# U of the first pairs gathered sooner, the first channel product behind the row sums, Q on 64 columns, n3's diagonal sooner, bias chunks 2 and 3 on VectorE

## The edit

- TensorE: the Q products write 64 columns instead of a doubled 128 (VectorE doubles them as it reads). The first channel product comes behind the row sums that `v_done` reports.
- ScalarE: `gather_u` for pairs 0 and 1 comes ahead of `n13_high(2)`, `w2_high` and `x_high(1)`; the low half of U has a semaphore of its own.
- VectorE: the diagonal of n3 comes ahead of the list of R rows. Chunks 2 and 3 of beta are multiplied and added here (`part_of_beta`), ahead of `n13_low(1)`. `evacuate_l(0, 0)` moves from ahead of `v_pick` to behind `picks()` in pair 0.
- GpSimd: adds VectorE's part to the sum, and the remaining chunks move up: 6 and 7 in pair 0, none in pair 1.

```diff
@@ TensorE
-                        last = nc.tensor.matmul(
-                            bank[m][:, 0:128], wpt_sb[:, k, cols(m)],
-                            bwt_sb[:, k, :].rearrange("p (o n) -> p o n", o=1).to_broadcast([128, 2, E1 * RK]),
-                            start=(k == 0), stop=(k == KT - 1))
+                        last = nc.tensor.matmul(bank[m][:, 0:E1 * RK], wpt_sb[:, k, cols(m)], bwt_sb[:, k, :],
+                                                start=(k == 0), stop=(k == KT - 1))
...
             pe.wait_ge(u_f_ready, KT)
-            channel_products(0, 0, 0)
             pe.wait_ge(pg_f_ready, 2)
             accumulate(bank[4][:, 0:RANKS], lambda k: ones[:, :], lambda k: pg_f[:, k, :]).then_inc(v_done, 1)
+            channel_products(0, 0, 0)
@@ ScalarE
             n13_high(1)
-            w2_high(0, 0)
-            n13_high(2)
-            x_high(1, 1, 1)
-            act.wait_ge(u_table_ready, 3 * KT)
+            act.wait_ge(u_table_ready, 2 * KT)
+            act.wait_ge(u_hi_ready, KT)
+            act.wait_ge(u_low_ready, KT)
             gather_u(first_combos[0], 0, 0)
             gather_u(first_combos[1], 1, 1)
+            n13_high(2)
+            w2_high(0, 0)
+            x_high(1, 1, 1)
             n13_high(3)
@@ VectorE
+            dve.wait_ge(loaded["w3t"], 16)
+            for k in range(KT):
+                diag = slice(128 * k, 128 * k + 128)
+                nc.vector.tensor_tensor(n3_sb[:, k, diag], n3_sb[:, k, diag], ident[:, :], ALU.add).then_inc(n3_ready, 1)
...
-            dve.wait_ge(loaded["w3t"], 16)
-            for k in range(KT):
-                diag = slice(128 * k, 128 * k + 128)
-                nc.vector.tensor_tensor(n3_sb[:, k, diag], n3_sb[:, k, diag], ident[:, :], ALU.add).then_inc(n3_ready, 1)
...
+            def part_of_beta():
+                dve.wait_ge(bias_gathered, 16)
+                dve.wait_ge(w2_plus_i, 1)
+                dve.wait_ge(u_low_ready, KT)
+                rows = C // CHUNKS
+                for i, chunk in enumerate((2, 3)):
+                    nc.vector.tensor_tensor(
+                        beta_part[i].rearrange("p (i o) -> p i o", o=C),
+                        w2_rows[:, chunk * rows * C:(chunk + 1) * rows * C].rearrange("p (i o) -> p i o", o=C),
+                        bias_rows[:, chunk * rows:(chunk + 1) * rows].rearrange("p (i o) -> p i o", o=1).to_broadcast([B, rows, C]),
+                        ALU.mult).then_inc(beta_part_step, 1)
+                dve.wait_ge(beta_part_step, 2)
+                nc.vector.tensor_tensor(beta_part[0], beta_part[0], beta_part[1], ALU.add).then_inc(beta_part_step, 1)
...
             x_low(0, 0)
+            part_of_beta()
+            n13_low(1)
+            n13_low(2)
             w2_low(0, 0)
-            n13_low(1)
             x_low(1, 1)
-            n13_low(2)
             n13_low(3)
             z_sum(0, 0)
-            dve.wait_ge(zeroed, 1)
-            evacuate_l(0, 0)
...
                     if isinstance(h, int) and t == 0:
                         picks()
+                        dve.wait_ge(zeroed, 1)
+                        evacuate_l(0, 0)
                         x_low(2, 2)
@@ GpSimd
-            multiply_add(2)
-            multiply_add(3)
+            add_part()
+            multiply_add(4, 2)
...
             z_mask(0, 0)
-            multiply_add(4)
+            multiply_add(5, 3)
...
                     if isinstance(h, int) and t == 0:
-                        multiply_add(5)
-                        multiply_add(6)
-                    if isinstance(h, int) and t == 1:
-                        multiply_add(7)
+                        multiply_add(6, 4)
+                        multiply_add(7, 5)
```

More of the change, by code:

```diff
@@ L23 @@
 CHUNKS = 8
+BETA_STEPS = (1, 2, 5, 7, 9, 11)
 f32, f32r, i32 = mybir.dt.float32, mybir.dt.float32r, mybir.dt.int32
@@ L170, in build @@
         u_f = s_sb
+        beta_part = [s_sb[i][:, :] for i in range(2)]
         qa_hi, qa_lo = g_all[:, 1, 0, :], g_all[:, 1, 1, :]
@@ L204, in build @@
         pg_done, pg_f_ready, p_hi_ready, p_ready = sem("pg_done"), sem("pg_f_ready"), sem("p_hi_ready"), sem("p_ready")
-        u_table_ready = sem("u_table_ready")
+        u_table_ready, u_low_ready = sem("u_table_ready"), sem("u_low_ready")
         v_done, v_ready, own_a_ready = sem("v_done"), sem("v_ready"), sem("own_a_ready")
@@ L209, in build @@
         beta_step, beta_ready = sem("beta_step"), sem("beta_ready")
+        beta_part_step = sem("beta_part_step")
         beta_turned, beta_cols_ready = sem("beta_turned"), sem("beta_cols_ready")
@@ L660, in _ @@
                     q_sb[:, m, :, :].rearrange("p c (e r) -> p c e r", e=E1),
-                    bank[m][:, 0:128].rearrange("p (c e r) -> p c e r", e=E1, r=RK),
+                    bank[m][:, 0:E1 * RK].rearrange("p (o e r) -> p o e r", o=1, e=E1).to_broadcast([128, 2, E1, RK]),
                     scale1_sb[:, :].rearrange("p (o e i) -> p o e i", o=1, i=1).to_broadcast([128, 2, E1, RK]), ALU.mult
@@ L792, in _ @@
                 hi, lo = (u_table[:, :, m, hl, RK:RB].rearrange("p (a e) r -> p e a r", e=E1) for hl in range(2))
-                minus_hi(lo, u_f[m][:, :].rearrange("p (e a r) -> p e a r", e=E1, r=RK), hi).then_inc(u_table_ready, 1)
+                minus_hi(lo, u_f[m][:, :].rearrange("p (e a r) -> p e a r", e=E1, r=RK), hi).then_inc(u_low_ready, 1)
             x_low(0, 0)
+            part_of_beta()
+            n13_low(1)
+            n13_low(2)
             w2_low(0, 0)
-            n13_low(1)
             x_low(1, 1)
-            n13_low(2)
             n13_low(3)
             z_sum(0, 0)
-            dve.wait_ge(zeroed, 1)
-            evacuate_l(0, 0)
             dve.wait_ge(v_done, 1)
@@ L825, in fold_beta @@
                 for i, half in enumerate((256, 128)):
-                    dve.wait_ge(beta_step, 2 * CHUNKS - 1 + i)
+                    dve.wait_ge(beta_step, BETA_STEPS[-1] + 1 + i)
                     nc.vector.tensor_tensor(beta_sum[:, 0:half], beta_sum[:, 0:half], beta_sum[:, half:2 * half], ALU.add
                                             ).then_inc(beta_step, 1)
-                dve.wait_ge(beta_step, 2 * CHUNKS + 1)
+                dve.wait_ge(beta_step, BETA_STEPS[-1] + 3)
                 for copy in range(2):
@@ L911, in _, with multiply @@
                                          bass.IndirectOffsetOnAxis(ap=cond_at, axis=0)).then_inc(w2_gathered, 16)
-            def multiply(chunk):
+            def multiply(chunk, use):
                 rows = C // CHUNKS
-                target = beta_sum[:, :] if chunk == 0 else beta_prod[:, chunk % 2, :]
+                target = beta_sum[:, :] if use == 0 else beta_prod[:, use % 2, :]
                 nc.gpsimd.tensor_tensor(
@@ L920, in multiply, with multiply_add, add_part @@
                     ALU.mult).then_inc(beta_step, 1)
[L922 to L927, removed]
+            def multiply_add(chunk, use):
+                multiply(chunk, use)
+                if use:
+                    pool.wait_ge(beta_step, BETA_STEPS[use])
+                    nc.gpsimd.tensor_tensor(beta_sum[:, :], beta_sum[:, :], beta_prod[:, use % 2, :], ALU.add).then_inc(beta_step, 1)
+            def add_part():
+                pool.wait_ge(beta_part_step, 3)
+                pool.wait_ge(beta_step, BETA_STEPS[1] + 1)
+                nc.gpsimd.tensor_tensor(beta_sum[:, :], beta_sum[:, :], beta_part[0], ALU.add).then_inc(beta_step, 1)
             def list_r(t, j):
@@ L942, in _ @@
             for chunk in range(2):
-                multiply_add(chunk)
+                multiply_add(chunk, chunk)
             pool.wait_ge(r_at_ready, GP)
```

## The program it belongs to

```python
x = x + einsum('bct,bcd->bdt', x, w0[subject]) + bias[subject][:, :, None]
x = x + x @ W_base.T + sc1 * (((x @ Wt.T) @ A1[e].T) @ B1[e].T) @ Wp.T      # e: 4 adapters, rank 16
x = x + einsum('bct,bcd->bdt', x, w2[condition])                             # 200 conditions
x = x + x @ W3.T + sc3 * (x @ A3[a].T) @ B3[a].T                             # a: 8 adapters, rank 16
```

## Baseline

| | us |
|---|---|
| time, median of 3 runs | 344.12 (344.01 to 344.61) |
| time of the profiled execution | 344.59 |
| its span | 342.5 |
| TensorE (PE) busy | 334.4 (98%) |
| VectorE (DVE) busy | 247.1 (72%) |
| ScalarE (ACT) busy | 229.4 (67%) |
| GpSimd (POOL) busy | 186.2 (54%) |
| TensorE busy in 29 to 40, 40 to 42, 42 to 50, 50 to 60 | 10.69, 1.86, 8.00, 10.00 |
| TensorE busy in 60 to 80 and in 80 to 342 | 18.90, 258.77 |

### Its profile

One profiled execution on the slowest core, in us unless ns is written; L12 is line 12 of the kernel. 1 busy time (PEld: TensorE's weight loads), 2 busy tenths in 40 slices (PEclk: granted clock), 3 DMA queues, 4 the chain that ended last, 5 costly groups with the idle time before them and its releaser, 6 DMA issues.

```text
span 342.5 us, 7616 instructions
## 1 busy us (share of the span) xinstructions
PE 334.4 (98%) x1587; PEld 269.7 (79%) x1587; DVE 247.1 (72%) x501; ACT 229.4 (67%) x636; POOL 186.2 (54%) x284
## 2 busy tenths in 40 slices
PE   7999999999999999999999999999999999999995
PEld 7845578678888888888888888888888888888884
DVE  2689598877677777777778777676777777777644
ACT  1149657867677777777776878676877777766640
POOL 1207899656556554556555555565555545565420
PEclk9999999999999999999999999999999999999999
DMA  7996874999888888988888897879788888886632
GB/s 200 414 407 164 194 282 97 265 312 284 261 240 246 264 211 262 248 251 242 251 238 256 229 266 236 235 248 260 235 238 260 220 270 232 253 239 198 185 123 93
DMA packets 53522, 82.28 MB, mean 240 GB/s; under 512 B 22513, under 2 KB 23026, under 8 KB 52866
## 3 DMA queue, kind: packets, MB, share of 16 engines
q1 hardware_dynamic: 47904, 62.81, 63.3%
q0 software_dynamic: 5296, 18.91, 17.8%
q10 hardware_dynamic: 306, 0.39, 0.4%
HBM read 62.16 MB, written 19.92 MB: 240 GB/s over the span
## 4 chain that ended last, share of the span: by engine, by line
PE 82%; DMA 9%; SPq 3%; DVE 2%; issue 1%; ACT 1%; DVEq 0%; ACTq 0%
PE bank L448 49%; PE bank L398 12%; PE bank L317 10%; PE bank L454 4%; PE bank L455 4%; DMA u_table<-wt 4%; PE bank L380 2%; DMA s_sb<-sum_batch 2%; DMA w_f<-w_batch 1%; DMA w_batch<-w_rows 1%; DMA sum_batch<-wbase_sb 1%; SPq L256 1%; SPq L251 1%; PE bank L428 1%; DVE x_hl L630 1%
## 5 line engine op out<-in xcount | busy, mean ns | idle before, releaser
L448 PE MATMUL bank<-n,x_hl 128*128 128x512 f32 x768 | 189.6, 395 | 0.0
L448 PEld LDWEIGHTS bank<-n,x_hl 128*128 128x128 f32 x768 | 140.0, 188 | 28.7
L954 POOL TENSOR_TENSOR zs<-zw 128x128 f32<-128x128 f32 x64 | 44.7, 699 | 107.1 <-DVE zw L776 106.9
L786 DVE SCALAR_TENSOR_TENSOR out_sb<-s_sb,beta_cols,bank 128x512 f32<-128x512 f32 x63 | 47.1, 747 | 60.2 <-issue 43.1
L933 POOL DMA_INDIRECT r_sb<-r_table,r_at x64 | 66.1, 1032 | 10.1 <-issue 3.2
L398 PE MATMUL bank<-g_hl,l_hl 128*128 128x512 f32 x189 | 53.7, 392 | 0.2 <-DVE out_sb L786 0.2
L630 DVE TENSOR_TENSOR x_hl<-x_f,x_hl 128x512 fp32r<-128x512 f32 x64 | 50.5, 789 | 2.1 <-ACT x_hl L516 0.8
L499 ACT CAST w_b<-w_table 128x64 fp32r x128 | 24.4, 243 | 41.2 <-issue 41.2
L529 ACT CAST g_hl<-bank 128x512 fp32r<-128x512 f32 x64 | 37.2, 582 | 16.0 <-PE bank L455 15.8
L493 ACT CAST u_sb<-u_table 128x256 fp32r x128 | 45.4, 402 | 1.2 <-issue 1.2
L630 DVE TENSOR_TENSOR g_hl<-bank,g_hl 128x512 fp32r<-128x512 f32 (+1 forms) x65 | 43.9, 676 | 2.3 <-ACT g_hl L529 2.3
(11 more groups left out here) (119 smaller groups left out, 292.7 us busy)
## 6 DMA issues: line engine op xcount, KB each, us to landing
x_f<-xt SPq DMA_DIRECT2D x64, 256.0 KB, 3.7
s_sb<-sum_batch SPq DMA_DIRECT2D x128, 128.0 KB, 3.3
out<-out_sb SPq DMA_DIRECT2D x63, 256.0 KB, 4.6
w_f<-w_batch SPq DMA_DIRECT2D x32, 128.0 KB
w_batch<-w_rows SPq DMA_DIRECT2D x1, 1792.0 KB, 7.4
u_table<-wpt SPq DMA_DIRECT2D x2, 512.0 KB, 5.7
wbase_sb<-wbase SPq DMA_DIRECT2D x1, 1024.0 KB, 8.8
n_sb<-w3t SPq DMA_DIRECT2D x1, 1024.0 KB, 10.9
```

The costliest lines, as they stand in the source:

```text
L448: nc.tensor.matmul(g_ps[even][:, :], x_hl[j][:, k, xp, :], n13[:, k, np_, :], start=(k == 0 and xp == 0 and np_ == 0), stop=False)
L786: nc.vector.scalar_tensor_tensor(out_sb[slot], s_sb[slot][:, :], beta_cols[:, bass.ds(t, 1)], out_ps[even][:, :], ALU.mult, ALU.add).then_ ...
L954: nc.gpsimd.tensor_tensor(zs[even][:, :], zw[even][:, 0:128], zw[even][:, 128:256], ALU.add).then_inc(zs_ready, 1)
```

## A guess before measuring

TensorE was taken as the bound, busy 334.4 of 342.5 us. Terms: -0.5 (U) - 0.7 (beta) + 1.1 (new wait) = -0.1 us, perhaps 0.1 us more from a freer GpSimd: 343.9 us, range 343.1 to 344.8.

## Timing with the edit

Slower: a run takes 0.83% more time than it did.

The changed kernel is slower. Its median was 347.87 us (346.15 to 349.92, six executions) beside 344.37 us (344.01 to 345.14) for the kernel before: ratio 1.0083, 95% interval 1.0058 to 1.0108. The ratio is not the quotient of the two medians (1.0102 here), and it leaves out executions more than 1.5% above the fastest of the same kernel. The profiled execution took 346.56 us with a span of 344.6 us, 2.1 us more than the 342.5 us of before.

A forecast was written before the change was run, and what follows sets the result against it.

The forecast's parts named there:

- Q on 64 columns: In the setup: should bring nothing, since TensorE later waits for the load of wt anyway and no transfer gets earlier.
- The evacuation behind the picks: Before the second channel product: a new TensorE wait of about 1.1 us, or 0.4 us if the pick meets no contention.
- U and n3: First Z product follows last N product at once, 0.5 us less; n3's diagonal makes VectorE wait about 0.8 us, unseen by TensorE.
- Beta: GpSimd loses a whole step in pair 1, so VectorE folds beta without waiting: 0.6 to 0.7 us less.

## Afterwards

### Why the prediction was wrong

The forecast was 343.9 us, in a range of 343.1 to 344.8 us; 347.87 us was measured.

**The main cause: Q on 64 columns costs TensorE its clock in the setup.** The prediction said that this step "should bring nothing", since TensorE later waits for the load of wt, and gave it no term in the sum. Alone in the kernel before, it made the kernel slower by 0.85% (0.60 to 1.10%): 348.07 us beside 344.75 us. With Q on 128 columns put back into the changed kernel, the product behind the load of wt began at 19.88 us, as early as before (19.97 us). In the trace with Q on 64 columns alone each matmul of Q took 421 ns or a little more instead of 275 ns, with half the columns, and the product behind the load of wt began at 23.96 instead of 19.97 us. In the first trace of the changed kernel the clock was up at the start of Q, fell to half from 10 to 16 us, and the same product was 2.73 us late. The step failed because it compared Q with the loads at the speed of before. The slack behind Q was a quarter of a microsecond of waiting for wt, while Q and part of the products behind it ran at half speed. And there was little to gain at full speed: 32 passes of 64 columns took 3.68 us, 32 of 128 columns 3.99 us.

A late load is not the cause, and the width alone is not either. Ten warm-up products, a pause and Q on 128 columns ran Q at full speed in all four traces (first pauses of 0.31 to 1.67 us). With ten, a pause (0.63 to 1.36 us) and 64 columns the full clock was missing in all three: it fell during Q in one, and was not up before about 17.5 us in the others. Twenty warm-up products, no pause and Q on 64 columns ran Q at full speed (345.16 us, ratio 0.9989). Whether the longer warm-up or the missing pause did that is not shown. When the clock rises differs between executions with the same ten warm-up products, which took 4.64, 4.47, 4.18 and 4.01 us. The Trainium skill (TensorE: Matmul & The Clock Gate, "What's actually happening") says the same, that the number of matmuls run at the low clock changes from run to run with the moment at which the kernel starts.

**The evacuation behind the picks: right in kind, too small in cost.** The prediction expected a wait of 1.1 us before the second channel product, with the evacuation ending near 46.2 us and TensorE there at 45.0. With Q on 128 columns put back, so that the setup ran at full speed, the evacuation ended at 46.0 us and the wait was 1.3 us. Measured were 1.3 us in the first trace too, and 1.8 and 2.0 us in others. Two things were missing. Behind the wait stood another of 0.4 us for `pick_a`, because the w2 low half ahead of it took 1.88 us beside GpSimd's beta work. The two rows, before and after:

```profile
46.65 0.68 DVE L630 TENSOR_TENSOR w_b<-w_f,w_b 128x512 fp32r<-128x512 f32 x1
```

```profile
50.12 1.88 DVE L633 TENSOR_TENSOR w_b<-w_f,w_b 128x512 fp32r<-128x512 f32 x1 [0.64 <-ACT w_b L507]
```

And in two traces the clock fell after the wait, for over 3 us. Alone in the kernel before, the move cost 0.43% (0.16 to 0.70%); a fall of the clock is not all of that, as two of the slower executions had mean clocks of 0.999 and 1.000. The pick's 0.97 us beside GpSimd's addition was sized rightly. The Trainium skill (SBUF — State Buffer, "SBUF: two separate sides") says that a VectorE instruction with two inputs in SBUF and a GpSimd instruction that reads SBUF share a pair of ports, and that whichever starts first holds it for the whole instruction. The durations here agree with taking turns: 0.68 us with no beta work of GpSimd beside it, 1.88 us with it. The order does not: by the record VectorE's started at 50.12 us and GpSimd's at 50.39, yet GpSimd's kept its usual 1.05 us and VectorE's lasted beyond it.

**U and n3: right.** The wait of 0.5 us for the gathered U is gone; from the product with wt to pair 0 the delay shrank from 2.73 to 1.97 us. The diagonal of n3 caused no wait of TensorE in the changed kernel. VectorE waited 0.8 and 0.9 us for w3t in the two traces with Q on 128 columns put back, where 0.8 us was forecast.

**Beta: right where it was looked for, and worth nothing.** GpSimd ended 4.8 us sooner and the wait of 0.7 us is gone. But with Q on 128 columns and the evacuation put back, and U and beta as in the change, the kernel took 344.91 us beside 344.75 us (ratio 0.9996, 0.9976 to 1.0017), which leaves no room for a saving of 1.2 us, as forecast for the two together. They came back as a longer wait in pair 5 (1.0 instead of 0.3 us), whose chain runs over the stored column sums and their loads and lets TensorE on at 69.2 to 69.6 us in the kernel before and in both kernels with Q put back. The prediction took the waits it removed off the time and did not ask what sets the time of the next wait behind them.

So the change consists of one step that costs 0.85%, one that costs 0.43% and a rest that the runs can't tell from nothing. Whether the two costs add up is open: their sum is 1.28%, and the changed kernel was measured 0.83% slower in one set of executions (0.58 to 1.08%) and 1.27% in another (0.81 to 1.74%).

Left open: the profiled execution with Q alone on 64 columns reads a mean clock of 1.00, unlike the five others, and yet has matmuls of 421 ns. The three executions of the changed kernel that read 0.999 and took 347.8 to 348.2 us may be of the same kind; no trace of them exists. What in a stretch of work makes the clock fall was not measured beyond the cases above.

### What to carry to other kernels

Making TensorE's work thinner behind a short warm-up and a pause can cost more than the work itself: ask of a change in the setup whether the clock stays up, and look at the duration of single matmuls, not only at the recorded clock. Before summing the waits that a change removes, follow the next wait behind them to what releases it; if that is a chain of transfers and their issues with a time of its own, the savings end there. Work that is moved "out of the way" on a helper engine must be checked against who waits for it next, with the contention it then meets.

### What the runs showed of the hardware

- A pass of an f32 matmul with 128x128 weights follows the last by about the same interval at 64 columns as at 128: (3.68 - 0.28) / 31 = 0.110 us, and (2.02 - 0.28) / 15 = 0.116 us or (3.99 - 0.28) / 31 = 0.120 us.
- The recorded granted clock reads 1.00 at the start of every trace here, while the ten warm-up products ran at about 0.22 us a pass and 421 ns a matmul, and two traces show all of Q run like that. 421 ns is also what the matmuls took where the record reads 0.50.
- A single wait of TensorE of 1.8 to 2.0 us was followed by 3 to 4 us at half clock in two traces. In two others with a wait of 1.3 us the record stayed at 1.00, and behind a wait of 1.67 us in the setup the matmuls of Q took 275 ns.
